# Keys and their exchanged halves from one product, queries rotated behind two, and first maxima that wait for the query heads alone

### What is the reference?

```
x = x + relu(A_norm @ (layernorm(x) @ W.T))            # A_norm from adj + eye and its degrees
x0 = layernorm(x)
h = rmsnorm(x0, ln1_w)
q = (h @ wq.T) as 4 heads x 32;  k, v = (h @ wk.T), (h @ wv.T) as 2 heads x 32
q = q * cos + rotate_half(q) * sin;  k = k * cos + rotate_half(k) * sin
k, v = each head repeated twice
y = softmax(causal(q k^T / sqrt(32))) v
x1 = x0 + y @ wo.T;  x1 = x1 + experts(rmsnorm(x1, ln2_w))
return x + x1
```

### What does the change do?

The weights of keys are no longer repeated for each query head. One matrix of 128 columns holds 64 key rows and the 64 rows of their exchanged halves, and one product gives both, the halves on partitions 64 to 127. VectorE reads these with the sine of the same partitions and writes to partitions 0 to 63. The semaphore is raised once behind the two query products and once behind the key product. Keys are stored once per key head (64 rows), and the attention stage loads them head by head, so that each load of the key heads becomes four. The load of the query heads has a semaphore of its own, and the maxima wait for that and the key heads; the scores wait for the stack.

```diff
-        wk, wk_half = sb("wk", [C, C]), sb("wk_half", [C, C])
+        wk = sb("wk", [C, 2 * KEYS])                                  # KEYS = NKV * HD = 64
...
-                dve.wait_ge(qk_ready, n + 1)
-                for m, (plain, half, hi) in enumerate(((ps_q, ps_q_half, q_hi), (ps_k, ps_k_half, k_hi))):
-                    nc.vector.tensor_tensor(rope_a, plain[:], cos, ALU.mult)
-                    steps.then(nc.vector.tensor_tensor(rope_b, half[:], sin, ALU.mult))
-                    steps.then(nc.vector.tensor_tensor(rotated[m][:], rope_a, rope_b, ALU.add))
+                turned = ((ps_q[:], ps_q_half[:], slice(0, P), slice(0, P), q_hi),
+                          (ps_k[0:KEYS], ps_k[KEYS:2 * KEYS], slice(0, KEYS), slice(KEYS, 2 * KEYS), k_hi))
+                for m, (plain, half, own, other, hi) in enumerate(turned):
+                    dve.wait_ge(qk_ready, 2 * n + m + 1)
+                    nc.vector.tensor_tensor(rope_a[own], plain, cos[own], ALU.mult)
+                    steps.then(nc.vector.tensor_tensor(rope_b[own], half, sin[other], ALU.mult))
+                    steps.then(nc.vector.tensor_tensor(rotated[m][:], rope_a[own], rope_b[own], ALU.add))
                     steps.then(nc.vector.tensor_copy(hi[:], rotated[m][:]))
...
-                for out, w in ((ps_q, wq), (ps_q_half, wq_half), (ps_k, wk), (ps_k_half, wk_half)):
-                    last = nc.tensor.matmul(out[:], w[:], hT, start=True, stop=True)
-                last.then_inc(qk_ready, 1)
+                nc.tensor.matmul(ps_q[:], wq[:], hT, start=True, stop=True)
+                nc.tensor.matmul(ps_q_half[:], wq_half[:], hT, start=True, stop=True).then_inc(qk_ready, 1)
+                nc.tensor.matmul(ps_k[:], wk[:], hT, start=True, stop=True).then_inc(qk_ready, 1)
...
-                sp.dma_start(q_heads[:, T % 2], dram["q_hi"][:, T * BT:(T + 1) * BT]).then_inc(queries_loaded, 16)
+                sp.dma_start(q_heads[:, T % 2], dram["q_hi"][:, T * BT:(T + 1) * BT]).then_inc(heads_loaded, 16)
...
-            sp.dma_start(k_heads[:, 0:2 * BT], dram["k_hi"][:, 0:2 * BT]).then_inc(keys_first, 16)
+            def load_keys(cols, loaded):
+                for h in range(NH):
+                    kv = h // NREP
+                    sp.dma_start(k_heads[h * HD:(h + 1) * HD, cols], dram["k_hi"][kv * HD:(kv + 1) * HD, cols]
+                                 ).then_inc(loaded, 16)
+
+            load_keys(slice(0, 2 * BT), keys_first)
             load_queries(0)
...
-            sp.dma_start(k_heads[:, 2 * BT:], dram["k_hi"][:, 2 * BT:]).then_inc(keys_rest, 16)
+            load_keys(slice(2 * BT, N), keys_rest)
+            sp.wait_ge(heads_loaded, 16)
             sp.wait_ge(queries_loaded, LOADS)
...
-                    pe.wait_ge(queries_loaded, LOADS * (T + 1))
+                    pe.wait_ge(heads_loaded, 16 * (T + 1))
...
             def scores_of(q, between):
                 if q in opens_half:
+                    pe.wait_ge(queries_loaded, LOADS * (opens_half[q] // 2 + 1))
                     pe.wait_ge(shift_placed, 16 * (opens_half[q] + 1))
```

More of the change, by code:

```diff
@@ L98, in graph_stage @@
     LATE = NB // 2
+    KEYS = NKV * HD
     LAST = NB - 1
@@ L161, in graph_stage @@
         cos, sin, hT = work[:, 4], work[:, 5], work[:, 6]
-        rotated = [sb(f"rotated{n}", [P, BT]) for n in range(2)]
+        rotated = [sb("rotated_q", [P, BT]), sb("rotated_k", [KEYS, BT])]
         reduced = [sb(f"reduced{n}", [P, BT]) for n in range(2)]
@@ L185, in graph_stage @@
         q_hi, q_lo = sb("q_hi", [P, BT], F16), sb("q_lo", [P, BT], F16)
-        k_hi, k_lo = sb("k_hi", [P, BT], F16), sb("k_lo", [P, BT], F16)
+        k_hi, k_lo = sb("k_hi", [KEYS, BT], F16), sb("k_lo", [KEYS, BT], F16)
         BANKS = KEPT_SPAN + 2
@@ L193, in graph_stage @@
         ps_degree = ps_degrees[:, 0:SUB]
-        ps_q, ps_q_half, ps_k, ps_k_half = ps_support, ps_gather[2], ps_gather[3], ps_degrees
+        ps_q, ps_q_half, ps_k = ps_support, ps_gather[2], ps_gather[3]
         ps_v = ps("ps_v", [P, SUB, NKV * HD])
@@ L271, in stack_keys @@
             for kv in range(NKV):
-                row = kv * NREP * HD
+                row = kv * HD
                 for part, src in ((0, k_hi), (1, k_lo), (2, k_hi)):
@@ L292, in load_x @@
                 sp.dma_start(x_in[:], x_dram[t]).then_inc(x_loaded, 16)
-            for w, d in ((wT, "wT"), (wq, "wq"), (wq_half, "wq_half"), (wk, "wk"), (wk_half, "wk_half"),
-                         (wv, "wv"), (ln1, "ln1")):
+            for w, d in ((wT, "wT"), (wq, "wq"), (wq_half, "wq_half"), (wk, "wk"), (wv, "wv"), (ln1, "ln1")):
                 sp.dma_start(w[:], dram[d]).then_inc(weights_loaded, 16)
@@ L466, in _ @@
         def _(act):
-            act.wait_ge(weights_loaded, 16 * 7)
+            act.wait_ge(weights_loaded, 16 * 6)
             def root_degrees(t):
@@ L547, in turn @@
                 last.then_inc(signal, 1)
-            pe.wait_ge(weights_loaded, 16 * 7)
+            pe.wait_ge(weights_loaded, 16 * 6)
             pe.wait_ge(constants_ready, 9)
@@ L684, in attention_stage @@
     SHIFTS = NH * SUB // 2
-    LOADS = 7 * 16
+    LOADS = 6 * 16
     units_of = lambda T: [T, *range(T)]
@@ L877, in attention_stage @@
         queries_loaded = sem("queries_loaded")
+        heads_loaded = sem("heads_loaded")
         keys_first = sem("keys_first")
@@ L964, in _ @@
                     sp.wait_ge(pair_used, q)
+                    sp.wait_ge(heads_loaded, 16 * (T + 2))
                     sp.wait_ge(queries_loaded, LOADS * (T + 2))
@@ L977, in _ @@
             sp.wait_ge(queries_loaded, LOADS * NB)
-            sp.wait_ge(keys_rest, 16)
+            sp.wait_ge(heads_loaded, 16 * NB)
+            sp.wait_ge(keys_rest, 16 * NH)
             sp.wait_ge(slots_emptied, 16 * (SLOT_FILLS + 1))
@@ L1441, in max_piece @@
                 if m == pieces_of[half][0]:
-                    pe.wait_ge(queries_loaded, LOADS * (T + 1))
+                    pe.wait_ge(heads_loaded, 16 * (T + 1))
                     if half == 4:
-                        pe.wait_ge(keys_rest, 16)
+                        pe.wait_ge(keys_rest, 16 * NH)
                 if m >= MAX_BUFFERS:
@@ L1563, in scores_of @@
                     scores(q, 1, kv)
-            pe.wait_ge(keys_first, 16)
+            pe.wait_ge(keys_first, 16 * NH)
             for half in range(2):
@@ L1969, in program @@
     for name, shape, dt in (("x1", (NB, P, SUB, C), F32), ("z", (NB, P, SUB, C), F32),
-                            ("lower", (NB, P, BT), F32), ("q_hi", (P, N), F16), ("q_lo", (P, N), F16), ("k_hi", (P, N), F16),
+                            ("lower", (NB, P, BT), F32), ("q_hi", (P, N), F16), ("q_lo", (P, N), F16), ("k_hi", (NKV * HD, N), F16),
                             ("slots", (NE * N + GROUP, ROW), F32), ("parts", (TOPK * N, C), F32)):
@@ L2012, in laid_out @@
     q_rows = np.arange(NH * HD).reshape(NH, HD)
-    k_rows = np.repeat(np.arange(NKV * HD).reshape(NKV, HD), NREP, axis=0)
+    k_rows = np.arange(NKV * HD).reshape(NKV, HD)
     wq, wk = a["ffn_wq"], a["ffn_wk"]
@@ L2020, in laid_out @@
         "wq": wq[q_rows.ravel()].T, "wq_half": wq[q_rows[:, half].ravel()].T,
-        "wk": wk[k_rows.ravel()].T, "wk_half": wk[k_rows[:, half].ravel()].T,
+        "wk": np.concatenate([wk[k_rows.ravel()], wk[k_rows[:, half].ravel()]]).T,
         "wv": a["ffn_wv"].T, "wo": a["ffn_wo"].T, "ln1": a["ffn_ln1_w"][:, None], "ln2": a["ffn_ln2_w"][:, None],
```

### What does the profiler show before the change?

One profiled execution on the slowest core, in us unless ns is written; L12 is line 12 of the kernel. 1 busy time (PEld: TensorE's weight loads), 2 busy tenths in 40 slices (PEclk: granted clock), 3 DMA queues, 4 the chain that ended last, 5 costly groups with the idle time before them and its releaser, 6 DMA issues. The chain is left out here.

```text
span 3522.5 us, 56503 instructions
## 1 busy us (share of the span) xinstructions
PE 3085.2 (88%) x22241; PEld 1353.5 (38%) x22241; DVE 2554.2 (73%) x2736; ACT 1423.8 (40%) x2843; POOL 1728.2 (49%) x1113
## 2 busy tenths in 40 slices
PE   2678889899989987998999999999999999957992
PEld 1334434344434432433433333333333333324661
DVE  8888887675554455779878977877987898616773
ACT  0000000000000003666666666666666666745661
POOL 0000000000321113776888699877699869763665
PEclk9778999999999997999999999999999999988996
DMA  9898876678667944440000000000000000002224
GB/s 376 349 391 366 349 308 267 282 296 302 254 261 292 359 155 167 160 164 13 29 18 18 7 24 17 11 8 7 7 17 18 11 2 17 9 26 93 74 74 154
DMA packets 157501, 506.75 MB, mean 144 GB/s; under 512 B 20081, under 2 KB 66298, under 8 KB 112326
## 3 DMA queue, kind: packets, MB, share of 16 engines
q1 hardware_dynamic: 111400, 448.58, 32.9%
q10 hardware_dynamic: 33024, 31.47, 2.7%
q0 software_dynamic: 12816, 23.11, 2.0%
HBM read 426.31 MB, written 75.37 MB: 142 GB/s over the span
## 5 line engine op out<-in xcount | busy, mean ns | idle before, releaser
L1223 DVE TENSOR_REDUCE unit_max<-ps_max 128x2 f32<-128x1024 f32 (+2 forms) x1088 | 1225.9, 1171 | 297.4 <-PE ps_max L1452 254.1
L998 POOL TENSOR_TENSOR chunk_sum<-chunk_sum,probs 128x1024 f32<-128x1024 f32 x480 | 1132.3, 2359 | 287.8 <-ACT probs L1093 277.1
L1093 ACT ACTIVATE probs<-ps_ring 128x512 f32<-128x512 f32 x2112 | 1089.8, 596 | 440.2 <-PE ps_ring L1471 408.1
L566 PE MATMUL ps_gather<-ring,keep_attended 128*128 128x512 f32 x1688 | 789.8, 625 | 140.1 <-DMA ring<-in_adj 121.4
L1471 PE MATMUL ps_ring<-q_stack,keep_shared 97*128 97x512 f16 x2112 | 673.9, 385 | 27.7 <-ACT probs L1093 22.2
L1486 PE MATMUL ps_acc<-probs,keep_shared 128*32 128x256 f32 (+1 forms) x8448 | 566.8, 386 | 0.0
L566 PEld LDWEIGHTS ps_gather<-ring,keep_attended 128*128 128x128 f32 x1688 | 332.6, 202 | 541.7 <-issue 541.7
L367 DVE TENSOR_TENSOR work<-work,ring 128x2048 f32<-128x2048 f32 x195 | 446.6, 2290 | 34.5 <-DMA ring<-in_adj 30.7
L342 POOL DMA_DIRECT2D scratch_lower<-lower x13 | 7.3, 560 | 805.0 <-ACT lower L484 805.0
L1452 PE MATMUL ps_max<-k_heads,q_heads 32*128 32x512 f16 (+3 forms) x2176 | 276.0, 378 | 69.9 <-DVE unit_max L1223 48.5
L1495 PE MATMUL ps_acc<-probs,keep_ones_heads 128*32 128x256 f32 (+1 forms) x4224 | 327.9, 380 | 0.0
(11 more groups left out here) (243 smaller groups left out, 2667.5 us busy)
## 6 DMA issues: line engine op xcount, KB each, us to landing
ring<-in_adj SPq DMA_DIRECT2D x302, 1024.0 KB, 13.9
keep_shared<-in_adj SPq DMA_DIRECT2D x45, 1024.0 KB, 10.8
scratch_slots<-empty_rows SPq DMA_DIRECT2D x16, 2080.0 KB, 14.3
moe_x_rows<-scratch_slots SPq DMA_DIRECT2D x39, 260.0 KB, 2.7
moe_parts<-scratch_parts SPq DMA_DIRECT2D x32, 256.0 KB, 4.2
x_in<-in_x SPq DMA_DIRECT2D x16, 256.0 KB, 13.3
x_in<-in_x ACTq DMA_DIRECT2D x16, 256.0 KB, 7.5
work<-in_cos ACTq DMA_DIRECT2D x16, 256.0 KB, 4.1
```

What stands on the lines that cost most here:

```text
L566: last = nc.tensor.matmul(bank[:], support[:, s * SUB + c, :], tile_of[g, is_again][:, c * BT:(c + 1) * BT], start=(first and c == 0), sto ...
L998: steps.then(nc.gpsimd.tensor_tensor(totals, totals, weights, ALU.add))
L1093: nc.scalar.activation(probs[:, q % SLOTS, i, kv, :, lo:], halves(bank)[:, :, lo:], ACT.Exp, scale=SCALE).then_inc(ring_read, 1)
L1223: nc.vector.tensor_reduce(unit_max[:, half % 2, heads, s % 2, unit], ps_max[:, base:base + HEADS, at:at + width], AX_X, ALU.max).then_inc( ...
```

### How fast was the old version?

| | |
|---|---|
| measured, median of 3 | 3518.84 us |
| the profiled execution | 3524.27 us, span 3522.5 us |
| TensorE matmul busy | 3085.2 us, 88% |
| VectorE busy | 2554.2 us, 73% |
| ScalarE busy | 1423.8 us, 40% |
| GpSimd busy | 1728.2 us, 49% |
| mean granted TensorE clock | 0.943 |
| rotations on VectorE, first to last start | 913.0 to 1318.6 us |
| first load of the attention stage issued | 1330.62 us |

### Did it help?

About level: a run takes 0.23% less time than it did.

| | before | after |
|---|---|---|
| measured, median of 20 runs each | 3521.81 us | 3511.09 us |
| ratio after to before, 95% interval | | 0.9977 (0.9970 to 0.9984) |
| the profiled execution, its span | 3524.27 us, 3522.5 us | 3511.51 us, 3509.8 us |
| matmul busy | 3085.2 us | 3067.9 us |
| VectorE busy | 2554.2 us | 2551.5 us |

By the ratio the kernel is 8.1 us faster (0.0023 x 3521.81; the interval is 5.6 to 10.6 us; the two medians lie 10.7 us apart). The forecast was 14 us. The old kernel's median here, over 20 runs, is 3 us above the one that the forecast started from.

A forecast was written before the change was run, and what follows sets the result against it. The prediction took TensorE to set the pace where the change acts. It summed 11 us in the second reads, 2.6 at the last block and 0.5 at the attention stage's opening to 14 us, so 3505 us, range 3498 to 3512.

The forecast's parts named there:

- the opening of the attention stage: First maxima waiting for the heads' load alone: some 2 us, less three more key loads ahead, counted as 0.5 us gained.
- price for three issues: At the attention stage's opening, three more key loads stand ahead of the heads' load, at about 0.45 us each.
- way to the other side: Matrix loads set the second reads; eight small key loads delay first placed maxima some 5 us net: 3524 us; slower 0.02.
- the stream of second reads: One product less in each of 15 blocks, 0.85 us each, 12.8 us on TensorE, of which 11 us counted.
- the last block: End of the graph stage: rotation starts with the key product, behind two products, so about 2.6 us go.
- the earlier rotation: In the second reads, rotation starting sooner gives back part of what TensorE's waits for the norm would take; no separate size.
- TensorE paces the second reads: Between 900 and 1290 us TensorE multiplies almost without a gap, waiting 5.4 us for the matrix and 16.1 us for the norm.
- the matrix loads did not begin to bind: Part of the 3524 us case: matrix loads set the second reads, removed products return as ring waits; slower 0.02.
- The rest of the attention stage: Behind the attention stage's opening, paced by maxima and scores, it stays as it is.

### Why was the prediction wrong in size?

The forecast was 3505 us, 14 us less; measured were 3511.09 us, and 8.1 us less by the ratio of the runs (5.6 to 10.6). The time lies inside the stated range of 3498 to 3512 us, near its upper end; the gain is little more than half of the forecast.

**The main cause: the key heads' loads in four parts.** The attention stage's first scores wait for a 2 KB transfer of the placed maxima. In the changed kernel it was issued at 1328.77 us, while four loads of the remaining keys were under way, and ScalarE waited 9.05 us for it; before it had waited 2.35 us. From the stage's first load to its first score it took 20.6 in place of 14.9 us, so 5.7 of the 14.2 us that the stage before it had gained went there. With the key loads alone split into four in the old kernel, the same stretch was 20.2 us and the whole 1.0016 of before. With the split loads left, but the remaining keys issued behind the placed maxima, it was 13.2 us, and the kernel took 3505.08 us (0.9957). With the changed kernel's keys loaded in one piece on 128 partitions it was 15.1 us.

**Why four loads are slower than one.** One load of 1792 KB over 128 partitions landed in 7.6 us, which is 241 GB/s; each of four loads of 448 KB over 32 partitions took about 8 us at the median, and the last may have landed 12 us behind the first one's issue (1323.18 us; the last was issued at 1324.58 us, the longest landing was 10.6 us). All transfers of the stretch together moved 292 GB/s at a DMA share of 0.89 before, and 192 GB/s at 0.95 after. The Trainium skill's page "SBUF — State Buffer", section "Door 1: The DMA port swizzle (why `[64,N]` ≈ `[32,N]`)", has partitions 0 to 31 reach 8 of the 16 ports; its section "Can I just issue two DMAs to hit both halves?" says that two transfers at once, on tiles at partitions 0 and 64, gain only 6% over one. By that rule four loads of 32 partitions stay below the rate of one over 128, and the trace agrees: 192 for 292 GB/s. The ports themselves were not tried apart from the form of the load.

**The step that failed: the opening of the attention stage.** It was put at a gain of 0.5 us, as 2 us from waiting for the heads alone, less the issue of three key loads at 0.45 us each. The first maximum did come 1.0 us sooner behind the stage's first load (4.50 for 5.50 us). But the sum priced the new loads by their issue only and stopped at the first maximum. It left out how long the large ones hold the DMA engines (a share of 0.95 over 12 us in place of 0.89 over 7.6 us), and what waits behind them. The term was -5.7 us and not +0.5 us. Its price for three issues was right: in the old kernel with split loads the first maximum came 1.4 us later. A delay of the placed maxima by some 5 us did stand in the prediction, as a part of its way to the other side, but it was put down to the number of loads and had little weight.

**The graph stage: right in sum, wrong in its parts.** Forecast were 11 us in the stream of second reads and 2.6 us at the last block. Measured were 12.1 us from the first to the last projection (400.8 to 388.7 us) and 2.4 us from there to the next stage (from the start of the key product, 1311.90 us, to the rotation's, 1314.73 us, it is 2.8 us; the rotation now starts 0.3 us behind that product). That the sum came out is partly luck. The prediction put 11 us on the product that TensorE no longer does, with the earlier rotation only giving back part of what waits would take. The product was worth 4.9 us: with a fourth product put back and the rotation left early, 9.6 of the 14.5 us remained. With the early rotation alone in the old kernel the gain was 9.4 us, of which 6.9 in the stream and 2.5 at the last block. With everything but the early rotation it was 7.3 us.

The rotation stands ahead of VectorE's other work on a block, which TensorE waits for in two ways. It waits for the norm: in the old kernel with the early rotation alone, one such wait fell from 4.8 to 3.0 us. And VectorE's adding up of a block releases the matrix loads of a later one: there one load was issued 1.7 us sooner behind its block's projection, and the stretch from that projection to the next took 27.9 in place of 30.7 us. Most other stretches gained 0.4 us or nothing. A product less, on the other hand, brought 0.85 us in most blocks and less than nothing where TensorE waited for the norm anyway; one such wait grew from 2.8 to 6.8 us. There VectorE itself waited, before the norm, for the store of the block before to land, 5.1 us with the product and 8.3 us without it. Why the store landed later was not tried.

**What held.** TensorE paces the second reads; the matrix loads did not begin to bind when it got quicker. Its one wait for a matrix tile was 5.36 us before and 4.90 us after, and no further one came. The rest of the attention stage kept its length: 1679.6 us from the first score to the last maximum, as in six other kernels.

**One trap in the two profiles.** Their spans differ by 12.7 us, more than the ratio of the runs. The old kernel's profiled execution ran a part of the attention stage at a granted clock of 0.96, where the changed one had 1.00, and took 1685.2 us for what took 1679.2 to 1679.9 us in every other trace. Who reads only the spans finds a recovery that the change does not bring.

**Open.** With the rotation alone the whole was 0.9991 (0.9981 to 1.0000), where the stage's trace gives 9.4 us, 0.9973. The start of the first projection differed by up to 5.8 us between traces, with the same work ahead of it, and by 2.2 us between two kernels with the same code up to the attention stage. What moves it was not found. The division of the graph stage's gain rests on traces, one execution of each kernel; the whole times of the kernels with the early rotation alone (0.9991) and with all but it (0.9992) do not tell the two apart.

### What carries over to other kernels?

Price a load by how long it occupies the DMA engines as well as by its issue, and look for the small load behind it that someone waits for; a load cut into parts of 32 partitions can take much longer than the one it replaces, and it is best issued behind the small one. Here that order alone took the changed kernel from 3511.09 to 3505.08 us. Where an engine's output starts a chain that others wait for, raise its semaphore as early as the consumer can use it; by the traces that was worth more here, 9.4 us, than the product that was removed, 4.9 us.

### What was not expected of the hardware?

- Four loads of 448 KB on 32 partitions each, in flight together, took about 8 us each, as long as one of 1792 KB on 128 partitions (7.6 us). A transfer of 2 KB issued while they were under way took 8.2 us, and 1.8 us when it was issued ahead of them.
- Operations with half the partitions cost the same, which had been assumed and is now measured: the rotation's last step took 0.68 us on 64 x 512 and 0.69 us on 128 x 512, and GpSimd's subtraction 1.14 and 1.15 us.
- Four stores of 32 KB per block in place of one of 64 KB cost 5.6 us over 16 blocks, through waits of VectorE on DMA of up to 10.17 us. The number of stores and their bytes, which doubled, were not tried apart.
